# Attention with fp4 feed-forward on eight cores: x1 built from centred parts, its deviation applied after the gate product, tiles 0 and 1 rounded singly, fewer and larger loads, two weight ratios on GpSimd

## The chip, the cores and the metric

The kernel runs on all eight cores of one Trainium2 chip. Each core computes one of the eight batches (512 tokens of 128 channels) and shares nothing with the others. The metric is the device time in microseconds (us) of the slowest core.

## What is computed

For each batch, with `ln` the normalisation of a row to mean 0 and deviation 1:

```
xn  = ln(x)                                    # eps 1e-5
q,k = gelu(xn Wq' + bq) + 0.21, gelu(xn Wk' + bk) + 0.21;   v = xn Wv' + bv
z   = 1 / (q . mean_tokens(k) + 1e-6)          # per token and head, 16 heads of 8 channels
att = rope(q) (rope(k)' v / 512) * z           # linear attention within a head
res = att + xn
x1  = x + ln(res) * gamma + beta               # eps 1e-12
f   = ln(x1)                                   # eps 1e-5
g,u = fp4(f) fp4(Wgate)', fp4(f) fp4(Wup)'     # hidden size 352
h   = silu(g) * u
out = x1 + fp4(h) fp4(Wdown)'
```

`fp4` rounds each block of 16 channels: scale = largest magnitude / 6 (at least 1e-12), the block divided by its scale is rounded to the grid 0, 0.5, 1, 1.5, 2, 3, 4, 6 with its sign, and multiplied by the scale again.

## The kernel before, in words

**Tiling.** The 512 tokens are four tiles of 128 rows, partition by partition. Two tiles are a pair. In the attention part everything goes by pairs; in the hidden part by tiles.

**Order.** Every engine runs one list of steps written out by hand at the end of its block, in that order, and each step waits on counters (semaphores) for its inputs and for the PSUM bank it overwrites. An engine therefore stands still at the first step of its list whose input is late, whatever stands behind it. There are eight PSUM banks, and which product uses which bank is a table at the start.

**The steps, by name.** `in_stats`, `in_norm` (VectorE) with `rstd_of_input` (GpSimd, a power of -0.5) make xn. `turn_xn` (TensorE) and `keep_xn` (ScalarE) transpose it. `project_keys_values`, `project_queries`, `rot_sin`, `rot_cos`, `rot_sum`, `keys_times_values`, `mask_heads` (writes `kv`), `turn_kv`, `q_cos_part`, `q_sin_part`, `out_cos`, `out_sin`, `denominators`, `invert_denominators`, `scale_out` are the attention. `spread_rows` (L864) copies gamma and beta to all partitions by a product with a column of ones, for which it needs the load `norm_row`; ScalarE takes them out of PSUM in `keep_rows` (L701).

**x1 and its rounding.** `add_residual` writes `res` and its row sum; ScalarE squares it (`square_res`), GpSimd makes 1/deviation from that (`rstd_of_res`, L614 and L607); VectorE subtracts the mean and multiplies by gamma (`centre_times_gamma`, L442), then multiplies by 1/deviation and adds x + beta (`add_x1`, L449), with x1's row sum as an extra output. From that sum ScalarE makes x1's squares (`square_x1`, L715) and x1 without its mean (`centre_x1`, L710). Then the largest magnitude of each block is taken (`x_amax`, L317), inverted (`x_recip`, L473), combined with x1's own 1/deviation from GpSimd into a scale (`x_scale`, L466) and an inverse (`x_inv`, L478), and multiplied in (`x_ratio`, L322). All of that goes by pairs.

**Rounding to the grid** is done by TensorE and by float arithmetic: ScalarE squares the ratio (`step`, L726), TensorE adds three products of step, ratio and step into a bank that a one-row product has opened (L970, L979, L981, L983), ScalarE widens the scale (L721, L756), TensorE transposes it (L990), ScalarE takes it out (L740), and VectorE multiplies grid and scale (`..._val`, L330). The letters w, x and h in `w_ratio`, `x_val`, `h_step` say whether it is a weight, x1 or h that is rounded.

**Hidden part.** For each tile: `gate` (L1037), ScalarE's `silu_of` (L764), `up` (L1051), `hid` (VectorE's product of both, L493), `h_amax` (L500), `h_inv` (L504), `h_ratio` (L508), `h_step`, `h_grid`, `h_val` and `down` (L1096). Tiles 0 and 1 have x1 added by TensorE (`residual`, L1086) and are taken out by ScalarE (`keep_y`, L768), tiles 2 and 3 get it from VectorE (`add_y`, L517).

**Warmth.** `keep_warm` (six products ahead of everything) and `stay_warm(12)` (L1103, between `residual(0)` and `x_turn_scale(0)`) are products whose result nobody reads.

**Loads.** SyncE issues, in this order: x of pair 0, x of pair 1, `w_kv` (128 KB), `rope_cos` and `rope_sin` (128 KB each), `params` (80.5 KB), the weights up and down (384 KB), `rope_ch` (512 KB). ScalarE issues the bias row, the gate weight (192 KB) and `norm_row`.

Of the kernel before, what the change touches and what calls it, by code (L numbers as in the profile page):

```python
# [8 lines left out]
P = 128  # L9
# [38 lines left out]
X_SCALE = abs(CENTRED) * FP4_MAX  # L48

WEIGHTS = ("gate", "up", "down")  # L50
PARAM_COLUMNS = P + 2 * HEADS + 1


KEYS_BY_VECTOR = 1

ADDED_BY_VECTOR = (2, 3)
# [3 lines left out]
class Fp4:  # L60
# [29 lines left out]
    def upper_halves(self, buffer, c, at):  # L90

        return buffer[:, c, at:at + P].bitcast(BF16).rearrange("p (n half) -> p n half", half=2)[:, :, 1]

# [4 lines left out]
def build(nc, x, bias_row_in, norm_row_in, w_kv_in, params_in, w_ffn_in, rope_cos_in, rope_sin_in, rope_ch_in, out):  # L98
# [3 lines left out]
    with ExitStack() as ctx:  # L102
# [9 lines left out]
        w_kv_tile = sb("w_kv", [P, 2 * P])  # L112
        w_kv = w_kv_tile[:, :]
        params = sb("params", [P, PARAM_COLUMNS])
        w_q = params[:, 0:P]
        mean_mask = params[:, P:P + HEADS]
        shift_mask = params[:, P + HEADS:P + 2 * HEADS]
        q_bias = params[:, P + 2 * HEADS:]
# [7 lines left out]
        rope_cos = sb("rope_cos", [P, TILES * COUPLES])  # L126
        rope_sin = sb("rope_sin", [P, TILES * COUPLES])
        rope_ch = sb("rope_ch", [P, 2, TOKENS])
        norm_row = sb("norm_row", [1, 2 * P])
        rows = sb("rows", [P, 2 * P])  # L130
        gamma_row, beta_row = rows[:, 0:P], rows[:, P:2 * P]
# [8 lines left out]
        w_ffn = sb("w_ffn", [P, 3, HIDDEN_PAD])  # L140
# [31 lines left out]
        x1 = sb("x1", [P, TILES, P])  # L172
        x1_sum = sb("x1_sum", [P, TILES])
        squares = {k: sb(f"{k}_squares", [P, TILES]) for k in norms[1:]}
        unread = sb("unread", [P, 2 * TILES, P])
        x1_c = sb("x1_c", [P, TILES, P])
        reciprocal = [sb(f"reciprocal{j}", [P, PAIR * P // FP4_BLOCK]) for j in range(PAIRS)]
# [10 lines left out]
        rows_bank = bank[3]  # L188
        query_bank = (bank[3], bank[3])
        key_sum_bank = bank[4]  # L190
        kv_bank = bank[0]
        out_bank = (bank[1], bank[1])
        w_scale_bank = (bank[2], bank[5], bank[6])
        w_grid_bank = (bank[3], bank[0], bank[7])
        x_scale_bank = (bank[5], bank[0])
        x_grid_bank = (bank[1], bank[5])
# [1059 lines left out]
```

## Time and profile before

| | |
|---|---|
| median of 3 runs | 42.0 us (41.92 to 42.28) |
| the profiled execution | 42.24 us |
| its span on the slowest core (5) | 40.5 us; the other cores 39.0 to 39.9 |
| VectorE busy on core 5 | 29.2 us, 72% of the span |
| ScalarE busy | 24.6 us, 61% |
| GpSimd busy | 10.6 us, 26% |
| TensorE busy | 35.6 us, 88% |

The span runs from the first to the last instruction of a core. The run's time is 1.7 us longer than the span of its slowest core: that stands outside what the profile shows. Products are pipelined, so TensorE's busy share is not a measure of its load; the distance from one start to the next is.

### The profile page before, as it was taken

Reading aid. Unit: us, or ns where it says so; the run is one execution under the profiler, and the core shown is the slowest. Engines: PE = TensorE matmul, PEld = TensorE weight load, DVE = VectorE, ACT = ScalarE, POOL = GpSimd, SP = SyncE. Lnnn points to the kernel's source line nnn. Section 1 sums busy time; section 2 is a strip of 40 time slices with the busy share of each in tenths; the row PEclk is TensorE's granted clock in tenths of the full one; section 3 lists DMA queues with packets and bytes.
Section 4 is the critical chain, followed back from the end, with each engine's and each line's share of the span. In section 5 each row is a group of like instructions: output and inputs, shape, how many; then the busy total and the mean of one; then the engine's idle time right before and its main releaser. Section 6 shows DMA issues by size and latency. Waiting matters only on the chain.

```text
span 40.5 us, 833 instructions; the slowest of 8 cores (39.0 to 40.5 us)
## 1 busy us (share of the span) xinstructions
PE 35.6 (88%) x243; PEld 25.1 (62%) x243; DVE 29.2 (72%) x102; ACT 24.6 (61%) x70; POOL 10.6 (26%) x31
## 2 busy tenths in 40 slices
PE   1996999399999999769999999999999999999400
PEld 1221442268699998368787476577866399799200
DVE  1302987500999698999999999999999999592300
ACT  0099100355580499999899799998189757852000
POOL 4789292009700000028054807400000000000000
PEclk9999999999999999999999999999999999999998
DMA  0079897996100000000000000000000000002051
GB/s 0 6 248 101 144 181 189 308 306 280 69 0 0 0 0 0 0 0 8 16 0 8 0 0 0 0 0 0 0 0 0 0 0 0 0 16 61 12 147 39
DMA packets 1880, 2.17 MB, mean 53 GB/s; under 512 B 210, under 2 KB 1620, under 8 KB 1876
## 3 DMA queue, kind: packets, MB, share of 16 engines
q1 hardware_dynamic: 1728, 1.92, 16.8%
q10 hardware_dynamic: 148, 0.20, 3.4%
q8 instruction: 2, 0.03, 0.4%
q14 instruction: 2, 0.02, 0.1%
HBM read 1.85 MB, written 0.26 MB: 52 GB/s over the span
## 4 chain that ended last, share of the span: by engine, by line
PE 65%; DMA 14%; DVE 8%; issue 3%; ACTq 2%; ACT 0%; DVEq 0%
DMA norm_row<-in_norm_row 14%; PE bank L1096 7%; PE bank L990 7%; PE bank L1037 6%; PE bank L1051 6%; PE bank L979 4%; PE bank L877 4%; PE bank L920 4%; PE bank L970 4%; PE bank L1103 4%; PE bank L983 3%; PE bank L981 3%; PE bank L1086 2%; PE bank L957 2%; PE bank L901 2%
## 5 line engine op out<-in xcount | busy, mean ns | idle before, releaser
L869 PE MATMUL bank<-const-bfloat16-1.0 128*1 128x512 bf16 x6 | 2.7, 624 | 0.8 <-PEq L1243 0.8
L857 PE MATMUL bank<-bias_rows,ones 128*128 128x512 f32 x4 | 3.0, 905 | 0.4 <-DMA bias_rows<-in_bias_row 0.4
L1037 PE MATMUL bank<-w_t,xq_t 128*128 128x352 f32 x8 | 3.1, 472 | 0.0
L1051 PE MATMUL bank<-w_t,xq_t 128*128 128x352 f32 x8 | 3.1, 466 | 0.0
L1096 PE MATMUL bank<-w_t,hq_t 128*128 128x128 f32 x24 | 3.1, 278 | 0.0
L740 ACT COPY fh_scale_t<-bank 128x384 f32<-128x384 f32 x4 | 1.8, 477 | 1.8 <-PE bank L990 1.8
L1096 PEld LDWEIGHTS bank<-w_t,hq_t 128*128 128x128 f32 x24 | 2.9, 191 | 0.0
L419 DVE BATCH_NORM_STATS2 stats<-x_in 128x6 f32<-128x128 f32 x4 | 1.0, 284 | 2.5 <-DMA x_in<-in_x 2.5
L857 PEld LDWEIGHTS bank<-bias_rows,ones 128*128 128x128 f32 x4 | 1.2, 324 | 2.3 <-issue 2.3
L775 ACT ACT_TABLE_LOAD x1 | 1.3, 1283 | 2.1 <-DVE bias_rows L519 2.1
L677 ACT COPY xn_t<-bank 128x256 f32<-128x256 f32 x2 | 0.7, 373 | 3.0 <-PE bank L850 3.0
L330 DVE SCALAR_TENSOR_TENSOR hq_t<-bank,fh_scale_t 128x384 f32<-128x384 f32 x4 | 2.1, 554 | 0.5 <-ACT fh_scale_t L740 0.5
L721 ACT ACTIVATE fw_wide_scale<-fw_scale 128x384 f32<-128x384 f32 x3 | 1.5, 518 | 1.6 <-DVE fw_scale L341 1.6
L614 POOL TENSOR_SCALAR res_spread<-res_squares 128x2 f32<-128x2 f32 x2 | 0.4, 224 | 7.5 <-ACT unread L705 7.5
L970 PE MATMUL bank<-rounder_row,lift_row 1*128 1x384 bf16 (+1 forms) x9 | 2.4, 316 | 0.0
L376 DVE SCALAR_TENSOR_TENSOR k_sin<-k,rope_sin 128x128 f32<-128x128 f32 x2 | 0.6, 294 | 2.4 <-ACT k L681 2.4
L983 PE MATMUL bank<-minus_rounder_identity,fh_step 128*128 128x128 bf16 x12 | 2.2, 219 | 0.0
L726 ACT ACTIVATE fh_step<-fh_ratio 128x352 bf16<-128x352 f32 x4 | 2.0, 494 | 0.4 <-DVE fh_ratio L508 0.4
L981 PE MATMUL bank<-off_tie_identity,fh_ratio 128*128 128x128 f16 x12 | 2.2, 219 | 0.0
L979 PE MATMUL bank<-rounder_identity,fh_step 128*128 128x128 bf16 x12 | 2.2, 218 | 0.0
L508 DVE SCALAR_TENSOR_TENSOR fh_ratio<-h,fh_inverse 128x352 f32<-128x352 f32 x4 | 2.1, 520 | 0.1
L500 DVE TENSOR_REDUCE fh_amax<-h 128x22 f32<-128x374 f32 x4 | 2.1, 526 | 0.0
(140 smaller groups left out, 110.4 us busy)
## 6 DMA issues: line engine op xcount, KB each, us to landing
rope_ch<-in_rope_ch SPq DMA_DIRECT2D x1, 512.0 KB, 7.3
w_ffn<-in_w_ffn SPq DMA_DIRECT2D x1, 384.0 KB, 6.6
x_in<-in_x SPq DMA_DIRECT2D x2, 128.0 KB, 3.0
out<-y SPq DMA_DIRECT2D x4, 64.0 KB, 2.0
w_ffn<-in_w_ffn ACTq DMA_DIRECT2D x1, 192.0 KB, 5.5
w_kv<-in_w_kv SPq DMA_DIRECT2D x1, 128.0 KB, 5.7
rope_cos<-in_rope_cos SPq DMA_DIRECT2D x1, 128.0 KB, 5.9
rope_sin<-in_rope_sin SPq DMA_DIRECT2D x1, 128.0 KB, 5.7
```

The source lines that it names most:

```text
L330: nc.vector.scalar_tensor_tensor(out=to, in0=grid[:, 0:f.padded], scalar=LIFT * ROUNDER, in1=f.scale_t[c][:, :], op0=ALU.subtract, op1=ALU ...
L500: nc.vector.tensor_reduce(fh.amax[t], h[:, t], AX.X, ALU.max, apply_absolute_value=True).then_inc(fh.amax_done, 1)
L857: nc.tensor.matmul(key_value_bank[j][:, :], ones[:, :], bias_rows[:, :].unsqueeze(1).to_broadcast([P, PAIR, 2 * P]), start=True, stop=Fals ...
L869: nc.tensor.matmul(warm_bank[0:1, :], nc.const_aps.tensor(1.0, [P, 1], BF16), nc.const_aps.tensor(1.0, [P, 512], BF16), start=True, stop=True)
L970: nc.tensor.matmul(to[:, 0:f.padded], lift_row[:, :], rounder_row[:, 0:f.padded], start=True, stop=False, skip_group_check=True)
L979: nc.tensor.matmul(to[:, at:at + P], step, rounder_identity[:, :], start=False, stop=False, skip_group_check=True)
L981: nc.tensor.matmul(to[:, at:at + P], ratio, off_tie_identity[:, :], start=False, stop=False, skip_group_check=True)
L983: last = nc.tensor.matmul(to[:, at:at + P], step, minus_rounder_identity[:, :], start=False, stop=(at + P == f.padded), skip_group_check=True)
L990: last = nc.tensor.transpose(to[:, at:at + P], f.wide_scale[:, c, at:at + P], identity)
L1037: nc.tensor.matmul(gate_bank[t][:, 0:HIDDEN], xq_t[:, t, :], w_gate_t, start=True, stop=True).then_inc(gate_product, 1)
L1051: nc.tensor.matmul(up_bank[t][:, 0:HIDDEN], xq_t[:, t, :], w_up_t, start=True, stop=True).then_inc(up_product, 1)
L1096: last = nc.tensor.matmul(down_bank[t][:, 0:P], hq_t[:, t, c, :], w_down_t[:, c, :], start=(t in ADDED_BY_VECTOR and c == 0), stop=(c == C ...
```

## The change

x1 is put together from parts that already have mean zero. ScalarE makes x minus its mean (`centre_x`, from the input's moments) and beta minus its mean (`mean_of_beta`, `centre_beta`); `centre_times_gamma` now gives its row sum, and ScalarE subtracts it (`centre_res_gamma`, on the path from `res_gamma` to `add_x1`). So `add_x1` writes the centred x1 at once, blocks of 16 with a seventeenth column that holds a lower bound. x1's own 1/deviation is no longer needed before the rounding: since fp4 scales with its input, the centred x1 is rounded as it is, and 1/deviation is multiplied into `silu_of` as its scale and into `hid`. `x_scale`, `x_inv` and `centre_x1` are gone. The mean of x1, needed at the end, is made on GpSimd (`mean_of_x1`).

Steps on x1 go by units: tile 0, tile 1, tiles 2 and 3. All four tiles get their x1 from `add_y` on VectorE; `residual`, `keep_y` and `stay_warm` are gone. The ratios of the weights up and down are made by GpSimd. Loads are joined: `w_kv` with gate, `params` with both rope tables, up with down; the second half of x is issued by ScalarE, ahead of its other loads. `spread_rows` moves behind the projections. The banks are dealt out anew.

```diff
-ADDED_BY_VECTOR = (2, 3)
+UNITS = ((0,), (1,), (2, 3))
...
         @block.sync
         def _(sp):
-            for j in range(PAIRS):
-                sp.dma_start(pair(x_in, j), pair(x_rows, j)).then_inc(x_loaded[j], 16)
-            sp.dma_start(w_kv, w_kv_in).then_inc(w_kv_loaded, 16)
-            sp.dma_start(rope_cos[:, :], rope_cos_in).then_inc(rope_cos_loaded, 16)
-            sp.dma_start(rope_sin[:, :], rope_sin_in).then_inc(rope_sin_loaded, 16)
+            sp.dma_start(pair(x_in, 0), pair(x_rows, 0)).then_inc(x_loaded[0], 16)
+            sp.dma_start(w_kv_gate[:, :], w_kv_gate_in).then_inc(w_kv_gate_loaded, 16)
             sp.dma_start(params[:, :], params_in).then_inc(params_loaded, 16)
-            sp.dma_start(w_ffn[:, 1:3], w_ffn_in[:, 1:3]).then_inc(ffn_loaded[1], 16)
+            sp.dma_start(w_up_down[:, :, :], w_up_down_in).then_inc(w_up_down_loaded, 16)
             sp.dma_start(rope_ch[:, :, :], rope_ch_in).then_inc(rope_ch_loaded, 16)
...
+            def up_down_amax():
+                dve.wait_ge(w_up_down_loaded, 16)
+                nc.vector.tensor_reduce(flat(fw.all_amax[:, 1:3, :]), fw.blocked(flat(w_up_down[:, :, :])), AX.X, ALU.max,
+                                        apply_absolute_value=True).then_inc(fw.amax_done, 1)
...
                 nc.vector.scalar_tensor_tensor(out=res_gamma[:, t, :], in0=res[:, t, :], scalar=res_mean[:, t:t + 1],
-                                               in1=gamma_row, op0=ALU.subtract, op1=ALU.mult).then_inc(res_gamma_done, 1)
+                                               in1=minus_gamma_rows[:, :], op0=ALU.subtract, op1=ALU.mult,
+                                               accum_out=res_gamma_sum[:, t:t + 1]).then_inc(res_gamma_done, 1)
...
-                nc.vector.scalar_tensor_tensor(out=x1[:, t, :], in0=res_gamma[:, t, :], scalar=rstd["res"][:, t:t + 1],
-                                               in1=x_beta[:, t, :], op0=ALU.mult, op1=ALU.add,
-                                               accum_out=x1_sum[:, t:t + 1]).then_inc(x1_done, 1)
+                nc.vector.scalar_tensor_tensor(out=x1_c[:, t, :, 0:FP4_BLOCK], in0=x_blocks(res_centred[:, t, :]),
+                                               scalar=rstd["res"][:, t:t + 1], in1=x_blocks(x_beta[:, t, :]),
+                                               op0=ALU.mult, op1=ALU.add).then_inc(x1_done, 1)
...
             def hid(t):
                 dve.wait_ge(silu_done, t + 1)
                 dve.wait_ge(up_product, t + 1)
-                nc.vector.tensor_tensor(h[:, t, :, 0:FP4_BLOCK], fh.blocked(silu[:, t, :]), fh.blocked(up_bank[t][:, 0:HIDDEN]),
-                                        ALU.mult).then_inc(h_done, 1)
+                dve.wait_ge(rstd_done["x1"], unit_of(t) + 1)
+                nc.vector.scalar_tensor_tensor(out=h[:, t, :, 0:FP4_BLOCK], in0=fh.blocked(up_bank[t][:, 0:HIDDEN]),
+                                               scalar=rstd["x1"][:, t:t + 1], in1=fh.blocked(silu[:, t, :]),
+                                               op0=ALU.mult, op1=ALU.mult).then_inc(h_done, 1)
...
             def w_ratio(a):   # GpSimd, for a = 1 and 2
+                pool.wait_ge(w_up_down_loaded, 16)
+                pool.wait_ge(inverse_below_tie_done, 1)
+                nc.gpsimd.tensor_tensor(fw.blocked(fw.ratio[:, a, :]), fw.blocked(w_ffn[a]),
+                                        fw.per_block(inverse_below_tie[:, a - 1, :]), ALU.mult).then_inc(w_ratio_done[a], 1)
...
             add_beta()
             set_pads()
+            below_tie()
+            w_ratio(1)
+            w_ratio(2)
             rstd_of_res(0)
+            rstd_of_res(1)
+            mean_of_x1(0)
+            rstd_of_res(2)
+            mean_of_x1(1)
             rstd_of_x1(0)
...
+            def centre_res_gamma(t):
+                act.wait_ge(res_gamma_done, t + 1)
+                nc.scalar.activation(res_centred[:, t, :], res_gamma[:, t, :], ACT.Identity, bias=res_gamma_sum[:, t:t + 1],
+                                     scale=CENTRED).then_inc(res_centred_done, 1)
...
-                nc.scalar.activation(silu[:, t, :], gate_bank[t][:, 0:HIDDEN], ACT.Silu).then_inc(silu_done, 1)
+                act.wait_ge(rstd_done["x1"], unit_of(t) + 1)
+                nc.scalar.activation(silu[:, t, :], gate_bank[t][:, 0:HIDDEN], ACT.Silu, scale=rstd["x1"][:, t:t + 1]
+                                     ).then_inc(silu_done, 1)
```

The lists of steps after the change, with loads and constants left out:

```
ScalarE: keep_xn(0) centre_x(2) keep_xn(1) centre_x(3) centre_x(1) keys(0) centre_x(0) values(0) values(1)
  mean_of_beta keys(1) queries(0) centre_beta w_widen(0) queries(1) w_widen(1) silu_table keep_kv_turned
  keep_gamma w_step(0) w_widen(2) w_step(1) square_res(0) w_step(2) square_res(1) centre_res_gamma(0)
  w_scales(0) square_res(2) centre_res_gamma(1) square_res(3) x_widen(0) w_scales(1) x_step(0) x_scales(0)
  centre_res_gamma(2) square_x1(0) centre_res_gamma(3) x_widen(1) x_step(1) square_x1(1) x_scales(1)
  silu_of(0) x_widen(2) w_scales(2) x_step(2) square_x1(2) x_scales(2) square_x1(3) silu_of(1) ...
VectorE: in_stats in_norm gate_amax rot_sin(0) rot_cos(0) up_down_amax w_scale rot_cos(1) rot_sin(1)
  key_heads rot_sum(1) w_inv q_cos(0) mask_heads w_ratio(0) q_sin(0) invert_denominators(0) q_cos(1) q_sin(1)
  scale_out(0) add_residual(0) invert_denominators(1) mean_of_res(0) add_residual(1) centre_times_gamma(0)
  scale_out(1) mean_of_res(1) add_residual(2) add_residual(3) centre_times_gamma(1) add_x1(0) mean_of_res(2)
  x_amax(0) centre_times_gamma(2) x_recip(0) add_x1(1) x_ratio(0) x_amax(1) w_val(0) centre_times_gamma(3)
  x_recip(1) x_val(0) add_x1(2) x_ratio(1) w_val(1) add_x1(3) x_amax(2) x_val(1) x_recip(2) x_ratio(2)
  hid(0) w_val(2) h_amax(0) x_val(2) h_inv(0) hid(1) h_ratio(0) h_amax(1) h_inv(1) hid(2) h_ratio(1)
  h_amax(2) h_val(0) h_inv(2) hid(3) h_ratio(2) h_amax(3) h_inv(3) h_val(1) h_ratio(3) add_y(0) h_val(2)
  h_val(3) add_y(1) add_y(2) add_y(3)
TensorE, end: ... h_turn_scale(2) h_grid(2) h_turn_scale(3) down(1) h_grid(3) down(2) down(3)
  (before: ... h_turn_scale(3) h_grid(3) down(1) down(2) down(3))
TensorE, start: ... turn_xn(0) open_denominators turn_xn(1) project_keys_values(0) and (1) spread_rows ...
  (before: ... turn_xn(0) spread_rows turn_xn(1) project_keys_values(0) and (1) open_denominators ...)
```

## Rows read from the trace of the kernel before

**Rows 1.** The page, part 4: shares of the chain that ended last.
```profile
DMA norm_row<-in_norm_row 14%; PE bank L1096 7%; PE bank L990 7%; PE bank L1037 6%; PE bank L1051 6%; PE bank L979 4%; PE bank L877 4%; PE bank L920 4%; PE bank L970 4%; PE bank L1103 4%; PE bank L983 3%; PE bank L981 3%; PE bank L1086 2%; PE bank L957 2%; PE bank L901 2%
```

**Rows 2.** Timeline of TensorE, core 5: start us, us, engine, line, tiles, count [idle before].
```profile
3.92 3.04 PE L857 MATMUL bank<-bias_rows,ones 128*128 128x512 f32 x4 [0.37 <-DMA bias_rows<-in_bias_row]
6.79 0.38 PE L850 MATMUL bank<-identity,xn 128*128 128x128 f32 x2
7.84 0.67 PE L864 MATMUL bank<-norm_row,ones_row 1*128 1x256 f32 x2 [0.66 <-DMA norm_row<-in_norm_row]
8.43 0.44 PE L850 MATMUL bank<-identity,xn 128*128 128x128 f32 x2
8.71 1.89 PE L877 MATMUL bank<-w_kv,xn_t 128*128 128x256 f32 x8
```

**Rows 3.** Timeline of VectorE, core 5: the marks between which the sum runs.
```profile
6.39 0.60 DVE L430 TENSOR_SCALAR xn<-x_in,moments,input_rstd 128x128 f32<-128x128 f32 x2 [0.19 <-POOL input_rstd L607]
10.19 0.29 DVE L376 SCALAR_TENSOR_TENSOR k_sin<-k,rope_sin 128x128 f32<-128x128 f32 x1 [2.35 <-ACT k L681]
13.93 0.29 DVE L402 TENSOR_TENSOR kv<-bank,block_mask 128x128 f32<-128x128 f32 x1 [0.19 <-PE bank L920]
33.99 0.53 DVE L508 SCALAR_TENSOR_TENSOR fh_ratio<-h,fh_inverse 128x352 f32<-128x352 f32 x1
37.97 0.29 DVE L517 TENSOR_TENSOR y<-bank,x 128x128 f32<-128x128 f32 x1 [0.39 <-PE bank L1096]
```

**Rows 4.** Windows, core 5: window, its length, busy us of PE, PEld, DVE, ACT, POOL, granted clock.
```profile
13.90:19.50 5.60, 5.08 (x38) 3.96 (x36) 5.36 (x21) 5.44 (x14) 1.16 (x2) 1.00 0.00 1
19.50:24.50 5.00, 5.00 (x51) 3.60 (x50) 4.80 (x25) 4.68 (x19) 1.92 (x4) 1.00 0.02 5
```

**Rows 5.** Timeline of VectorE, core 5: a pair's rounding chain, and one weight's ratio.
```profile
21.57 0.25 DVE L473 RECIPROCAL reciprocal<-fx_amax 128x16 f32<-128x16 f32 x1
21.74 0.28 DVE L466 TENSOR_SCALAR fx_scale<-fx_amax,x_rstd 128x8 f32<-128x8 f32 x2
21.93 0.17 DVE L478 SCALAR_TENSOR_TENSOR fx_inverse<-x_rstd,reciprocal 128x16 f32<-128x16 f32 x1
22.13 0.42 DVE L322 SCALAR_TENSOR_TENSOR fx_ratio<-x_c,fx_inverse 128x256 f32<-128x256 f32 x1
...
24.66 0.55 DVE L322 SCALAR_TENSOR_TENSOR fw_ratio<-w_ffn,fw_inverse 128x384 f32<-128x384 f32 x1
25.13 0.41 DVE L317 TENSOR_REDUCE fx_amax<-x_c 128x16 f32<-128x256 f32 x1
```

**Rows 6.** Timeline, core 5: the end, from the last step to the last value.
```profile
34.55 0.50 ACT L726 ACTIVATE fh_step<-fh_ratio 128x352 bf16<-128x352 f32 x1 [0.39 <-DVE fh_ratio L508]
35.20 0.22 PE L979 MATMUL bank<-rounder_identity,fh_step 128*128 128x128 bf16 x1
35.70 2.24 PE L1096 MATMUL bank<-w_t,hq_t 128*128 128x128 f32 x18
```

**Rows 7.** Timeline of ScalarE, core 5, in the x1 stage.
```profile
16.75 0.20 ACT L783 ACTIVATE table_probe<-ones 128x1 f32<-128x1 f32 x1
26.59 0.45 ACT L764 ACTIVATE silu<-bank 128x352 f32<-128x352 f32 x1
```

**Rows 8.** Timeline of GpSimd and VectorE, core 0: the two engines side by side.
```profile
8.16 1.27 POOL L655 TENSOR_TENSOR x_beta<-x_in,rows 128x512 f32<-128x512 f32 x1 [2.48 <-ACT rows L701]
9.29 0.29 DVE L376 SCALAR_TENSOR_TENSOR k_sin<-k,rope_sin 128x128 f32<-128x128 f32 x1 [2.52 <-ACT k L681]
10.16 0.29 DVE L376 SCALAR_TENSOR_TENSOR k_sin<-k,rope_sin 128x128 f32<-128x128 f32 x1
```

**Rows 9.** The chain of waits, core 5 (start us, us, what): unread products, and one gate product.
```profile
21.38 1.42 PE bank L1103 x12
...
29.18 0.59 PE bank L1037 x2
```

**Rows 10.** One line's instructions (L857), core 0: duration ns min/median/max.
```profile
L857 PE MATMUL bank<-bias_rows,ones x4: 593/1028/1222, 3.5 to 6.2; 128*128 128x512 f32 x4
```

More of the change, by code:

```diff
@@ L525, in _ @@
             in_norm(1)
-            w_amax(0)
+            gate_amax()
             rot_sin(0)
             rot_cos(0)
+            up_down_amax()
+            w_scale()
+            rot_cos(1)
             rot_sin(1)
-            rot_cos(1)
+            key_heads()
             rot_sum(1)
-            w_amax(1)
-            w_amax(2)
-            key_heads()
-            w_scale()
+            w_inv()
+            q_cos_part(0)
             mask_heads()
-            q_cos_part(0)
-            w_inv()
+            w_ratio(0)
@@ L551, in _ @@
+            add_residual(2)
+            add_residual(3)
             centre_times_gamma(1)
             add_x1(0)
+            mean_of_res(2)
+            x_amax(0)
+            centre_times_gamma(2)
+            x_recip(0)
             add_x1(1)
-            scale_out(1)
+            x_ratio(0)
+            x_amax(1)
             w_val(0)
-            add_residual(2)
-            add_residual(3)
-            x_amax(0)
-            mean_of_res(1)
-            x_recip(0)
-            x_scale(0)
@@ L562, in _ @@
-            x_inv(0)
-            x_ratio(0)
-            centre_times_gamma(2)
             centre_times_gamma(3)
+            x_recip(1)
+            x_val(0)
             add_x1(2)
+            x_ratio(1)
+            w_val(1)
             add_x1(3)
-            x_val(0)
-            w_val(1)
-            w_ratio(2)
-            x_amax(1)
-            x_recip(1)
-            x_scale(1)
-            x_inv(1)
+            x_amax(2)
+            x_val(1)
+            x_recip(2)
+            x_ratio(2)
@@ L575, in _ @@
             hid(0)
-            x_ratio(1)
+            w_val(2)
             h_amax(0)
+            x_val(2)
+            h_inv(0)
             hid(1)
-            w_val(2)
-            x_val(1)
-            h_inv(0)
+            h_ratio(0)
             h_amax(1)
-            h_ratio(0)
             h_inv(1)
+            hid(2)
             h_ratio(1)
-            hid(2)
             h_amax(2)
@@ L593, in _ @@
             h_inv(3)
+            h_val(1)
             h_ratio(3)
-            h_val(1)
+            add_y(0)
             h_val(2)
             h_val(3)
+            add_y(1)
             add_y(2)
@@ L980, in close_grid @@
                                      start=False, stop=False, skip_group_check=True)
[L981 removed]
+                    nc.tensor.matmul(to[:, at:at + P], ratios, off_tie_identity[:, :],
                                      start=False, stop=False, skip_group_check=True)
[L983 to L984 removed]
@@ L985, in close_grid @@
-                last.then_inc(f.grid_product, 1)
-            def turn_scale(f, c, to):
-                pe.wait_ge(f.wide_scale_done, c + 1)
-                for at in range(0, f.padded, P):
-                    last = nc.tensor.transpose(to[:, at:at + P], f.wide_scale[:, c, at:at + P], identity)
-                last.then_inc(f.scale_turned, 1)
+                    last = nc.tensor.matmul(to[:, at:at + P], steps, minus_rounder_identity[:, :],
+                                            start=False, stop=(at + P == width), skip_group_check=True)
```

650 lines of the change are left out of this document (358 added, 292 removed).

## The prediction, as it was recorded before the run

> **What bounds the kernel now.** I read the chain of waits first. It runs back from the end almost wholly on TensorE and then, at the front, into one load: the wait for `norm_row` is 14% of the chain [rows 1]. The reader should see two different things there. At the front, on core 5, TensorE has turned the first pair of xn by 7.2 us, the second pair of xn is ready at 6.99 us, and yet `turn_xn(1)` starts at 8.43 us, because `spread_rows` stands ahead of it in the list and its load is late; the first key product starts at 8.71 us [rows 2, 3]. Behind that, the windows show VectorE busy 5.36 of 5.60 us and 4.80 of 5.00 us, with ScalarE at 5.44 and 4.68 [rows 4]. TensorE looks full too, but 1.42 us of it are twelve products that nobody reads [rows 9]. So from 13.9 us on VectorE and ScalarE set the pace together, and TensorE takes over only at the end: after the last `h_ratio` VectorE has 0.53 us of work and then waits for products.
>
> The kernel is therefore four pieces of core 5's span of 40.5 us: front to `rot_sin(0)` at 10.19; then to `mask_heads` at 13.93, 3.74 us; then to the last `h_ratio` at 33.99, 20.06 us; then to the end of the last `add_y` at 38.26, 4.27 us [rows 3]. The last store adds 2.2 us and what lies outside the span 1.7 us; the change leaves both. The profiled run took 42.24 us and the median is 42.0, so I take the difference from the profiled sum and subtract it from 42.0.
>
> **Front.** `spread_rows` moves behind the key products. What held core 5 (1.4 us from xn ready to `turn_xn(1)`) goes; next late is the transposition itself. TensorE is free of the first pair at about 7.2 us, `keep_xn(0)` takes 0.4 us, the key product starts at about 7.7 instead of 8.71: 1.0 us. The new `centre_x` steps stand ahead of `keys(0)`; two of them end before the product is ready, a third delays it by under 0.1 us, so `rot_sin(0)` starts at 9.2. Bound below: the bias row now stands behind half of x in ScalarE's queue. If it lands 0.4 us later, L857 starts 0.4 us later and the gain is 0.6. On cores where `norm_row` was early the gain is about 0.5, but the time is that of the slowest core. Bound above: 1.2 us.
>
> **Loads.** The joined load `w_kv` with gate is issued second, not third; both its parts were there for core 5's first key product at 8.71. I price this at nothing: the cover is the 7.7 us until the first key product, and every us beyond that would cost a full us. `up_down_amax` is moved ahead of `rot_cos(1)`, so it needs its load at 10 us; VectorE's queue would stand behind it.
>
> **Second piece, `rot_sin(0)` to `mask_heads`.** VectorE's steps by their start-to-start distances: two rotations of sine 0.41 each, two of cosine 0.34 each, the sum 0.35, the joined maximum of 768 columns 0.95, `w_scale` 0.15, `key_heads` 0.2, and moved in from the next piece `w_inv` 0.51 and `q_cos(0)` 0.34. That is 4.0, with a wait 4.1 us against 3.74: +0.4. `mask_heads` at 13.3.
>
> **Third piece, to the last `h_ratio`,** 20.06 us before. Out: the two moved steps, 0.85. Out: two weight ratios, 0.47 each (24.66 to 25.13) [rows 5], 0.94. Out: `x_scale` 0.19 and `x_inv` 0.20 for a pair (21.74 to 22.13) [rows 5], twice, 0.78. In: a third unit. It splits one pair in two, so each of the maximum, the inverse, the ratio, the value and the mean pays its fixed part once more, which I take as 0.1 each, as a 16-column inverse takes 0.17 from start to start [rows 5]; with the gaps of short dependent steps 0.8. In: `h_val(1)` stands ahead of the last `h_ratio`, 0.47. The row sum moves from `add_x1` to `centre_times_gamma`: nothing. `hid` with a scale: the same kind of step as a value from PSUM, nothing. Sum 20.06 - 0.85 - 0.94 - 0.78 + 0.8 + 0.47 = 18.8. The last `h_ratio` starts at 13.3 + 18.8 = 32.1, 1.9 us earlier than before.
>
> This assumes that the others keep up. ScalarE: from the end of its table load at 16.9 to the end of `silu_of(1)` at 27.0 it took 10.1 us, almost without a gap [rows 7]. The new list has the same steps there plus `keep_kv_turned`, `keep_gamma` and a third unit, 11.2 us; the table load now ends at 14.2, so `silu_of(1)` ends at 25.4, 1.6 us earlier. `centre_res_gamma` costs no more than `centre_x1` did, but it sits in the path to `add_x1`; the waits that it makes are covered by steps of other tiles. TensorE loses the 1.42 us of unread products and two `residual` steps, which pays for its in-order waits. GpSimd's two ratios: `x_beta` takes 1.27 us for 512 columns [rows 8], so 0.95 each; started at 14.4 they end at 16.3, just ahead of the first `rstd_of_res` at 16.6. Covered by 0.3 us; beyond that they delay `add_x1(0)`.
>
> **Last piece,** 4.27 us before: ratio 0.53, step 0.5, then the nine grid products 35.20 to 35.86, then eighteen down products until 37.95, because `down(1)` stood behind the grid [rows 6]. Now `down(1)` is ahead of it and `down(2)` runs while the value is made: ratio 0.53, step 0.55, grid 0.8, value 0.6, six products and their way out 0.85, `add_y` 0.3: 3.6 us, -0.65.
>
> **Sum.** Last `add_y` ends at 32.1 + 3.6 = 35.7 instead of 38.26: -2.6. A walk through the four lists, step by step with the waits, gives 35.1, since it drops the small stalls that the 20.06 us hold: -3.2. I take -2.7, nearer to the sum, because it goes by measured distances: 42.0 - 2.7 = 39.3 us.
>
> **Rivals.**
> *A: order.* Four lists in lock step with three engines near full; each misjudged wait stands in front of a whole list. Against my sum speak the waits of `add_x1` for GpSimd and ScalarE; for it, that steps of other tiles lie between. Price 0.8 to 1.8: 40.1 to 41.1.
>
> *B: GpSimd and VectorE block each other.* The row on it: on core 0 `x_beta` is on record from 8.16 to 9.43 us, and a VectorE step with two inputs from SBUF starts at 9.29 and takes 0.29 us, as the one at 10.16 with GpSimd quiet does [rows 8]. So no blocking is seen, but over 0.14 us only. If there is blocking, `x_beta` (now beside the rotations) and the two ratios (beside `q_sin`, `q_cos`, `add_residual`) hold VectorE for 0.5 to 0.9 us each: 1.5 to 2.6 in all, 40.8 to 41.9. The Trainium skill ("SBUF — State Buffer", Who interferes with whom) states that a VectorE instruction with two SBUF inputs and a GpSimd instruction that reads SBUF exclude each other, the later one blocking until the first finishes; by that rule this rival is the case, and 41.3 the time.
>
> *C: slower than before: TensorE at its lower speed.* The same 128x512 product took 1.19 and 0.59 us on one core, before and after it had been busy for some us [rows 10], and the granted clock was 1.00 in every window since [rows 4]. The change takes the twelve products away, and the stage between `out_sin(1)` and `gate(0)` now has waits in it. A gate product takes 0.59 us [rows 9]; at half speed each costs 0.6 more. It decides once more than about 2.7 us of TensorE's work runs at half speed while TensorE has no slack, five of the eight gate and up products; half of the hidden part at half speed gives 43 to 44. Against it: no gap of the new order is longer than the 0.66 us that TensorE already sat out before [rows 2].
>
> *D: no gain.* The chip time is that of the slowest of eight cores, and one late joined load (`w_kv` with gate) gives the front back and more: 41.6 to 42.4.
>
> **How the numbers follow.** Forecast (38.4 to 40.0) 0.58; A 0.16; B 0.12; C 0.06; D 0.08. Runs of this kernel differ by up to 0.9%, so 1% (41.6 and 42.4) is about what can be told from no change. Faster: all of the forecast and A, most of B: 0.84. Same: D and a tail of B: 0.09. Slower: C and a little of D: 0.07. The range 38.3 to 41.0 holds the forecast, A and the lower edge of B; below 38.3 even the walk would need a further 0.5 us.
>
> **What would show it.** Front: first L877-type product near 7.7 us, and no wait for `norm_row` ahead of it. `mask_heads` near 13.3, the last `h_ratio` near 32, its distance to the last `add_y` near 3.6. A: VectorE idle over 0.2 us before `add_x1`, `x_val` or `hid(1)`. B: VectorE steps on two SBUF tiles longer than their 0.29 or 0.42 us exactly while GpSimd has a ratio or `x_beta`. C: gate products of 1.2 us, or a granted clock of 0.5 in a window of the x1 stage. I am wrong if the third piece is not shorter than 19.5 us: then what was taken off VectorE was not what set the pace.

## The result, and the profile after

The changed kernel takes 43.69 us (median of 4 runs, 43.57 to 44.17), the kernel before, in the same comparison, 41.96 us (4 runs, 41.55 to 42.28): a ratio of 1.047, 95% interval 1.035 to 1.059. It is slower, where the prediction said 39.3 us and faster. The profiled run took 43.64 us.

The cores, of the changed kernel (the granted clock is 1.000 on all eight):

```profile
core 3: 41.4 us, clock 1.000
core 4: 40.0 us, clock 1.000
core 5: 41.5 us, clock 1.000
core 6: 39.3 us, clock 1.000
```

The other four lie between 39.2 and 40.0. The chip's time is that of cores 3 and 5, and what sets them apart is over before the first `rot_sin(0)` at 10.9 us. The chain that ended last (the page, part 4, core 5):

```profile
PE 49%; DVE 18%; issue 12%; ACT 7%; DMA 6%; POOL 1%; ACTq 1%; DVEq 0%; POOLq 0%
PE bank L951 9%; DMA bias_rows<-in_bias_row 6%; PE bank L1198 6%; PE bank L1084 5%; PE bank L972 4%; DVE fh_ratio L549 4%; DVE q_sin L433 4%; PE bank L1065 3%; PE bank L1074 3%; PE bank L990 3%; PE bank L944 3%; DVE fh_amax L541 2%; PE bank L1076 2%; PE bank L1078 2%; PE bank L1144 2%
```

The wait for `norm_row`, 14% before [rows 1], is gone. In its place stand the bias row's load (6%) and the four products that spread it (L951, 9%, 3.75 us). TensorE at the front, first core 5, then core 6, then core 4:

```profile
2.06 1.49 PE L964 MATMUL bank<-const-bfloat16-1.0 128*1 128x512 bf16 x3
4.08 3.75 PE L951 MATMUL bank<-bias_rows,ones 128*128 128x512 f32 x4 [0.53 <-DMA bias_rows<-in_bias_row]
7.62 0.63 PE L944 MATMUL bank<-identity,xn 128*128 128x128 f32 x2
9.28 2.01 PE L972 MATMUL bank<-w_kv_gate,xn_t 128*128 128x256 f32 x8
...
3.57 2.75 PE L951 MATMUL bank<-bias_rows,ones 128*128 128x512 f32 x4
6.17 0.49 PE L944 MATMUL bank<-identity,xn 128*128 128x128 f32 x2
7.28 1.91 PE L972 MATMUL bank<-w_kv_gate,xn_t 128*128 128x256 f32 x8
...
3.50 3.60 PE L951 MATMUL bank<-bias_rows,ones 128*128 128x512 f32 x4
```

On core 5 the warm-up products (L964) end at 3.55 us, TensorE stands idle for 0.53 us until the bias row lands, and then every product is slow: four bias products in 3.75 us, a pair's transpositions 0.63 instead of 0.4 to 0.5, the first key product at 9.28 instead of 7.28. Core 3 shows the same (4.09, 3.75, an idle time of 0.54). Core 4, with no idle time, is nearly as slow in the bias products (3.60) but not behind them: its transpositions take 0.38 and 0.44 us, its first key product starts at 7.88 and its front is 9.43. The products of L951, core 5, duration ns min/median/max:

```profile
L951 PE MATMUL bank<-bias_rows,ones x4: 1061/1061/1193, 4.1 to 6.8; 128*128 128x512 f32 x4
```

A window of that stretch: length, busy us of PE, PEld, DVE, ACT, POOL, granted clock, DMA share, GB/s.

```profile
4.10:7.80 3.70, 3.70 (x5) 1.53 (x6) 2.90 (x14) 0.13 (x1) 1.44 (x3) 1.00 0.87 213
```

Before, one core had both 593 and 1222 ns for this product [rows 10]. All four now take 1.06 us or more, about twice 0.59, as TensorE's levels of 1.2 and 2.4 GHz are to each other, while the granted clock of the window reads 1.00. I call this half pace. That it is the lower of the two levels is read from the durations alone.

Then the marks on VectorE, core 5, and under them GpSimd beside it:

```profile
10.88 0.29 DVE L419 SCALAR_TENSOR_TENSOR k_sin<-k,params 128x128 f32<-128x128 f32 x1 [3.54 <-ACT k L754]
13.88 0.94 DVE L402 SCALAR_TENSOR_TENSOR k_heads<-params,bank 128x16 f32<-128x16 f32 x1 [0.27 <-PE bank L996]
16.09 0.29 DVE L445 TENSOR_TENSOR kv<-bank,block_mask 128x128 f32<-128x128 f32 x1
16.77 1.06 DVE L433 SCALAR_TENSOR_TENSOR q_sin<-q_t,rope_ch 128x256 f32<-128x256 f32 x1
18.02 0.79 DVE L433 SCALAR_TENSOR_TENSOR q_cos<-q_t,rope_ch 128x256 f32<-128x256 f32 x1
18.73 0.41 DVE L433 SCALAR_TENSOR_TENSOR q_sin<-q_t,rope_ch 128x256 f32<-128x256 f32 x1
35.65 0.51 DVE L549 SCALAR_TENSOR_TENSOR fh_ratio<-h,fh_inverse 128x352 f32<-128x352 f32 x1
39.14 0.35 DVE L559 SCALAR_TENSOR_TENSOR y<-bank,x_mean,x_c 128x128 f32<-128x128 f32 x1 [0.57 <-PE bank L1198]
...
13.52 1.27 POOL L694 TENSOR_TENSOR x_beta<-beta_rows,minus_x 128x512 f32<-128x512 f32 x1 [7.28 <-ACT beta_rows L783]
16.45 2.08 POOL L726 TENSOR_TENSOR fw_ratio<-w_up_down,inverse_below_tie 128x384 f32<-128x384 f32 x2
```

Two `q_sin` of the same shape stand in VectorE's list: 1.06 us while GpSimd runs a ratio, 0.41 us once it is quiet. `key_heads`, 16 columns, takes 0.94 us and ends at 14.82, just after `x_beta` (14.79).

In the prediction's four pieces (core 5; before from [rows 3]; from the first `rot_sin(0)` on, the changed kernel's pieces are the same on every core where no load is late; on cores 2 and 7 one is):

| us | before | predicted | after |
|---|---|---|---|
| front, to `rot_sin(0)` | 10.19 | 9.2 | 10.88 |
| to `mask_heads` (`kv`) | 3.74 | 4.1 | 5.21 |
| to the last `h_ratio` | 20.06 | 18.8 | 19.56 |
| to the end of the last `add_y` | 4.27 | 3.6 | 3.84 |
| sum | 38.26 | 35.7 | 39.49 |

On the six other cores the front is 8.20 to 9.43. So there are two questions: what makes the front of two cores long, and what became of the 1.6 us that the pieces behind it were to give back.

### The profile page after: what moved, and what is told of

Its sections match the earlier page's. It is cut to its first block, busy times and chain, and to the rows that moved or that the text cites. A ratio compares the mean times of both kernels' runs of the same rounds, so it can differ in the third digit from the quotient of the medians.

```text
span 41.5 us, 834 instructions; the slowest of 8 cores (39.2 to 41.5 us)
## 1 busy us (share of the span) xinstructions
PE 36.3 (87%) x228; PEld 24.9 (60%) x228; DVE 29.7 (72%) x100; ACT 25.9 (62%) x78; POOL 15.6 (38%) x46
## 3 DMA queue, kind: packets, MB, share of 16 engines
q1 hardware_dynamic: 1296, 1.98, 17.4%
## 4 chain that ended last, share of the span: by engine, by line
PE 49%; DVE 18%; issue 12%; ACT 7%; DMA 6%; POOL 1%; ACTq 1%; DVEq 0%; POOLq 0%
PE bank L951 9%; DMA bias_rows<-in_bias_row 6%; PE bank L1198 6%; PE bank L1084 5%; PE bank L972 4%; DVE fh_ratio L549 4%; DVE q_sin L433 4%; PE bank L1065 3%; PE bank L1074 3%; PE bank L990 3%; PE bank L944 3%; DVE fh_amax L541 2%; PE bank L1076 2%; PE bank L1078 2%; PE bank L1144 2%
## 5 line engine op out<-in xcount | busy, mean ns | idle before, releaser
L951 PE MATMUL bank<-bias_rows,ones 128*128 128x512 f32 x4 | 3.8, 1094 | 0.5 <-DMA bias_rows<-in_bias_row 0.5
L694 POOL TENSOR_TENSOR x_beta<-beta_rows,minus_x 128x512 f32<-128x512 f32 x1 | 1.3, 1272 | 7.3 <-ACT beta_rows L783 7.3
L1198 PE MATMUL bank<-w_t,hq_t 128*128 128x128 f32 x24 | 3.6, 285 | 0.0
L964 PE MATMUL bank<-const-bfloat16-1.0 128*1 128x512 bf16 x6 | 2.7, 626 | 0.8 <-PEq L1336 0.8
L419 DVE SCALAR_TENSOR_TENSOR k_sin<-k,params 128x128 f32<-128x128 f32 x2 | 0.6, 290 | 3.5 <-ACT k L754 3.5
L854 ACT ACTIVATE silu<-bank,x_rstd 128x352 f32<-128x352 f32 x4 | 2.2, 551 | 0.8 <-PE bank L1144 0.8
L1065 PE MATMUL bank<-rounder_row,lift_row 1*128 1x384 bf16 (+2 forms) x10 | 2.7, 302 | 0.0
L951 PEld LDWEIGHTS bank<-bias_rows,ones 128*128 128x128 f32 x4 | 1.2, 325 | 2.5 <-issue 2.5
L533 DVE SCALAR_TENSOR_TENSOR h<-bank,x_rstd,silu 128x352 f32<-128x352 f32 x4 | 2.2, 556 | 0.5 <-issue 0.5
L794 ACT ACTIVATE unread<-res,res_sum 128x128 f32<-128x128 f32 x4 | 1.6, 397 | 1.2 <-DVE res L478 1.2
```

The lines of the kernel that those rows point to most:

```text
L533: nc.vector.scalar_tensor_tensor(out=h[:, t, :, 0:FP4_BLOCK], in0=fh.blocked(up_bank[t][:, 0:HIDDEN]), scalar=rstd["x1"][:, t:t + 1], in1= ...
L854: nc.scalar.activation(silu[:, t, :], gate_bank[t][:, 0:HIDDEN], ACT.Silu, scale=rstd["x1"][:, t:t + 1]).then_inc(silu_done, 1)
L951: nc.tensor.matmul(key_value_bank[j][:, :], ones[:, :], bias_rows[:, :].unsqueeze(1).to_broadcast([P, PAIR, 2 * P]), start=True, stop=Fals ...
L964: nc.tensor.matmul(warm_bank[0:1, :], nc.const_aps.tensor(1.0, [P, 1], BF16), nc.const_aps.tensor(1.0, [P, 512], BF16), start=True, stop=True)
L1065: nc.tensor.matmul(to[:, 0:width], lift_row[:, :], rounder_row[:, 0:width], start=True, stop=False, skip_group_check=True)
L1198: last = nc.tensor.matmul(down_bank[t][:, 0:P], hq_t[:, t, c, :], w_down_t[:, c, :], start=(c == 0), stop=(c == CHUNKS - 1))
```

## Experiments

**Does a GpSimd step that reads SBUF hold VectorE?** Two kernels made from the one before: each adds two GpSimd steps that nobody reads, behind the weights' inverses.

```
b_pool_reads                                      b_pool_writes
+ pool.wait_ge(fw.inverse_done, len(WEIGHTS))     + pool.wait_ge(fw.inverse_done, len(WEIGHTS))
+ for a in (1, 2):                                + for a in (1, 2):
+     nc.gpsimd.tensor_tensor(idle_out[..],       +     nc.gpsimd.memset(idle_out[:, a - 1, :], 0.0)
+         w_ffn[:, a, :], fw.inverse[a], mult)
```

> The kernel before, with two GpSimd tensor_tensor steps of 128x384 added once the weights' inverses are there; they read SBUF and nobody reads what they write. Blocking theory: VectorE steps with two SBUF inputs that come up while one of them runs (q_sin, w_ratio, add_residual) are held until it ends, so one or two of them show 0.8 to 1.1 us instead of 0.29 to 0.55, and the distance from the first k_sin to the end of the last add_y, 28.07 us in the kernel before, grows by 0.8 to 1.5 us. No-blocking theory: every VectorE step keeps its duration and the distance stays 28.0 to 28.2.

> The same place in the kernel before, but two GpSimd memsets of 128x1024, which write SBUF and read nothing. If it is the reading side that the two engines share: no VectorE step is longer, distance 28.0 to 28.2 us. If any GpSimd step of about 1 us holds VectorE: as with the reading steps, 28.9 to 29.6.

b_pool_reads took 45.18 us and b_pool_writes 44.28 (2 runs each), but the granted clock was below 1.00 on seven cores of the one and on three of the other, so only cores at 1.000 are read. The reading steps, core 6, and the writing steps, core 0:

```profile
14.54 2.00 POOL L671 TENSOR_TENSOR idle_out<-w_ffn,fw_inverse 128x384 f32<-128x384 f32 x2 [4.24 <-DVE fw_inverse L347]
14.65 1.19 DVE L323 SCALAR_TENSOR_TENSOR fw_ratio<-w_ffn,fw_inverse 128x384 f32<-128x384 f32 x1
```
```profile
13.78 1.85 POOL L671 MEMSET idle_out<- 128x1024 f32 x2 [4.21 <-DVE fw_inverse L347]
13.91 0.55 DVE L323 SCALAR_TENSOR_TENSOR fw_ratio<-w_ffn,fw_inverse 128x384 f32<-128x384 f32 x1
```

Beside a reading step `w_ratio(0)` takes 1.19 us; beside a writing one 0.55, the time of such a step before [rows 5]. The distance from the first `rot_sin` to the last `y` is 28.71 us in the first, against 28.07 before, and 28.06 in the second: the 0.64 us that VectorE was held come out at the end whole. I had expected 0.8 to 1.5 us. Only the first of the two reading steps held anything; beside the second VectorE had `invert_denominators` and `scale_out`, each with an input from PSUM, and `scale_out` kept its 0.42 us.

**What does the holding cost in the changed kernel?** From here on "bias first" means that SyncE issues both halves of x, and the bias row stands first on ScalarE's queue.

```
  SyncE:   + for j in range(PAIRS): dma_start(pair(x_in, j), ...)
  ScalarE: - dma_start(pair(x_in, 1), pair(x_rows, 1))
  c_no_reads, with bias first: x_beta and two ratios
  - nc.gpsimd.tensor_tensor(...)
  + nc.gpsimd.memset(idle_out[..], 0.0); nc.gpsimd.memset(<the step's output>, 1.0)
```

> The kernel a_bias_first, with x_beta and the two weight ratios of GpSimd replaced by pairs of memsets of about the same length, so beta, the residual x and the ratios of up and down are left out of what it computes; order and waits are unchanged. Blocking theory: key_heads goes back from 0.94 to 0.24 us, the two held q steps from 1.06 and 0.79 to 0.42, and the distance from the first k_sin to the end of the last add_y falls from 28.61 to 26.8 to 27.2 us. Order theory (the long distance is due to waits of the new lists): it stays above 28.2.

One run, 40.2 us. This kernel leaves beta, the residual x and the ratios of up and down out of what it computes; it only measures their cost. The same VectorE steps as above, core 5:

```profile
11.76 0.24 DVE L404 SCALAR_TENSOR_TENSOR k_heads<-params,bank 128x16 f32<-128x16 f32 x1
13.94 0.42 DVE L435 SCALAR_TENSOR_TENSOR q_sin<-q_t,rope_ch 128x256 f32<-128x256 f32 x1
14.54 0.36 DVE L435 SCALAR_TENSOR_TENSOR q_cos<-q_t,rope_ch 128x256 f32<-128x256 f32 x1
```

`key_heads` is 0.70 us shorter, `q_sin` 0.64, `q_cos` 0.43. The distance falls from 28.61 to 26.94 us: the second piece 4.51 (-0.70), the third 18.60 (-0.96), the last 3.83. The holding costs 1.67 us of the distance. The second piece still is 0.4 over the predicted 4.1; the third is 0.2 under the predicted 18.8.

**The front: what the bias row's place costs.** Bias first alone, and the changed kernel with a longer warm-up (`WARM_UP` 8 and 10 for 6).

> The changed kernel with the loads issued as before in one point: both halves of x by SyncE, so that the bias row is ScalarE's first load again. Theory front: in the changed kernel the bias row waits behind x, TensorE stands still for up to 0.54 us after its warm-up, and on some cores all products up to 9.5 us then run at half speed; with the row first the gap is under 0.4 us on every core, no core has its turn_xn products at half speed, and the slowest core's first key product starts by 8.0 us instead of 9.3: run time 42.0 to 42.8 against 43.7. Theory that the speed on single cores has nothing to do with the gap: one or two cores of eight are slow again, 43.5 to 43.9.

> The changed kernel with eight unread products at the start instead of six, so that TensorE is busy until 4.4 us, past the landing of the bias row at 3.5 to 4.1. Theory front: without a gap no core runs its bias and turn_xn products at half speed for all of their time, slowest first key product by 8.3 us: 42.2 to 43.0. Rival: the bias products are only pushed back by 0.4 to 0.9 us and the slow cores stay: 43.9 to 44.5.

> The changed kernel with ten warm-up products instead of six, so that TensorE is busy until about 5.3 us, past the latest landing of the bias row seen so far (4.97). Gap theory (what costs a core its pace is that TensorE stands idle for half a us just before the bias products): no core takes 3.7 us for the four bias products; each starts them at 5.0 to 5.4, takes 2.0 to 3.0, and turns xn at 0.4 to 0.5 us a pair; first key product 8.0 to 8.5 everywhere, time 42.8 to 43.3 with all cores alike within 1 us. Lateness theory (the late start itself does it, by what else is in flight or by the time since the engine's start): the cores whose row lands late still take 3.7 us, the first key product comes at 9.5 or later there, and the time is 43.7 or more. Distance from the first k_sin to the last y 28.61 in both.

Bias first: 42.16 us, ratio to before 1.002 (0.993 to 1.011), so about 1.5 us of the changed kernel's time is the late bias row. The bias products start at 3.48 to 3.57 on every core, no core is at half pace throughout, and the distance is still 28.61 on the cores without a late load. The slowest front is now 9.25 us, as predicted (9.2), but not for the predicted reason: on core 0 TensorE waits for the joined load. Core 2, the slowest of the eight in this (3.37 us), doubles its pace only at the end:

```profile
3.48 3.37 PE L951 MATMUL bank<-bias_rows,ones 128*128 128x512 f32 x4
6.69 0.38 PE L944 MATMUL bank<-identity,xn 128*128 128x128 f32 x2
```

Core 0's key products:

```profile
7.67 1.99 PE L972 MATMUL bank<-w_kv_gate,xn_t 128*128 128x256 f32 x8 [0.84 <-DMA w_kv_gate<-in_w_kv_gate]
```

Eight warm-up products: 43.1 us in the median, with runs at 42.33 and 42.43 (their ratio to before is 1.008, 0.996 to 1.020) and at 43.77 and 44.08, so it helped in some and not in others; in that of 43.77 the slowest core also had a granted clock of 0.959. In the profiled one, of 44.08 us, seven cores find the row there as the warm-up ends or shortly after (4.00 to 4.33) and take 1.98 to 3.09 us; on core 1 it lands at 4.97, and the first key product starts at 9.71, where I had expected 8.3 at the latest. Core 1 with eight products, and core 0 with ten:

```profile
2.06 2.34 PE L964 MATMUL bank<-const-bfloat16-1.0 128*1 128x512 bf16 x5
4.97 3.75 PE L951 MATMUL bank<-bias_rows,ones 128*128 128x512 f32 x4 [0.57 <-DMA bias_rows<-in_bias_row]
8.51 0.64 PE L944 MATMUL bank<-identity,xn 128*128 128x128 f32 x2
```
```profile
2.06 3.19 PE L964 MATMUL bank<-const-bfloat16-1.0 128*1 128x512 bf16 x7
5.18 2.34 PE L951 MATMUL bank<-bias_rows,ones 128*128 128x512 f32 x4
7.36 0.38 PE L944 MATMUL bank<-identity,xn 128*128 128x128 f32 x2
```

Ten: 42.92 us, ratio 1.023 (1.014 to 1.031), all cores of the profiled run between 39.4 and 40.6. No core waits for the row or is at half pace throughout; the bias products start as late as 5.19 and take 1.98 to 2.34 us. A late start alone therefore doesn't slow TensorE; standing idle just ahead of it goes with the slow cores. That more products stood ahead is a second difference, which this run doesn't separate from the missing idle time; core 1 with eight products was slow all the same. Ten products cost their own time, 0.8 us more than bias first.

**The same load moved in the kernel before.**

```
  b_bias_late: before, with ScalarE issuing pair(x_in, 1) ahead of the bias row
```

> The kernel before, with one load moved as the change moves it: the second half of x is issued by ScalarE, ahead of the bias row, instead of by SyncE. Nothing else differs. Front theory (the bias row behind half of x is what makes cores run their whole front at half pace): on one to three cores the bias row lands 0.5 us or more after TensorE's warm-up products end, those cores take about 3.7 us for the four bias products instead of 2.0 to 3.1, their xn transpositions take 0.6 us a pair instead of 0.4, and their first k_sin comes later than 10.2 us; the time is 0.5 to 1.5 us above before's (42.5 to 43.5), less than in the changed kernel, since there it is a wait for the norm row that sets the slowest core. The norm row is one place further back too, which could add up to 0.5 us of the same sign. Rival (the slow cores belong to other parts of the change: four large loads, the key product's place): no core takes 3.7 us, and the time is before's. The distance from the first k_sin to the last y is 28.07 us in both.

45.41 us (4 runs, 44.71 to 46.49; before 41.93): more than I expected by 2 us. Here the row lands at 4.07 to 5.73 us, and six of eight cores take 3.66 to 3.75 us for the bias products, where I had expected one to three. The slowest, core 7, and core 1:

```profile
5.73 3.75 PE L857 MATMUL bank<-bias_rows,ones 128*128 128x512 f32 x4 [2.18 <-DMA bias_rows<-in_bias_row]
9.27 0.63 PE L850 MATMUL bank<-identity,xn 128*128 128x128 f32 x2
```
```profile
4.68 1.96 PE L857 MATMUL bank<-bias_rows,ones 128*128 128x512 f32 x4 [1.14 <-DMA bias_rows<-in_bias_row]
```

So that one move makes the kernel before slow by itself, and the distance behind it stays at 28.07 us on six cores. It puts the gate weight and `norm_row` one place back too, but on core 7 TensorE waits for neither. On cores 3 and 7 the half pace goes on through the eight key products (3.62 us instead of 1.89), and the distance is 28.9. There the loads are over, so traffic isn't what halves the pace; a window of core 3, columns as above:

```profile
10.00:13.60 3.60, 3.60 (x10) 2.42 (x8) 0.83 (x3) 0.81 (x3) 1.84 (x5) 1.00 0.03 10
```

But cores 1 and 2 sat idle for 1.14 and 0.52 us and still ran at full pace: the idle time makes half pace likely, not certain. Over the profiles of the changed kernel, a_warm8 and this one, nine of eleven cores with 0.5 us or more of it are slow; of the cores with less, none takes 3.66 us or more, though core 4 of the changed kernel comes to 3.60 with no idle time. Why the row lands later here than in the changed kernel (4.09 at most) stays open; the other loads are in another order.

**A version without both costs.** Bias first in each. c_ratio_vector gives the ratios of up and down back to VectorE; c_beta_early brings beta's way forward; c_both does both.

```
  c_ratio_vector: GpSimd - below_tie w_ratio(1) w_ratio(2)
                  VectorE + w_ratio(1) behind q_sin(1), w_ratio(2) behind scale_out(1)
                  ScalarE   w_step(2) moved behind square_res(3)
  c_beta_early:   TensorE   spread_rows moved right behind turn_xn(0), into bank 5
                  ScalarE   all centre_x ahead of keep_xn(0), mean_of_beta behind it,
                            centre_beta behind values(0)
```

> a_bias_first with the ratios of up and down made by VectorE again, one behind q_sin(1) and one behind scale_out(1) (w_step(2) moves behind square_res(3)). Blocking theory: q_sin and q_cos are no longer held (-1.0 us), the ratios cost VectorE 0.94 us, and part of the first one hides in the wait for out_sin: distance 28.2 to 28.6, time equal to a_bias_first within 1%. If GpSimd's ratios were a gain as I had summed: distance 29.5, time 43.

> a_bias_first with gamma and beta spread right behind turn_xn(0) into a bank of their own, the four centre_x steps ahead of keep_xn(0), and beta centred behind values(0), so that GpSimd's x_beta runs beside the joined maximum (one SBUF input) instead of beside key_heads. Blocking theory: key_heads 0.24 us, kv earlier, distance 28.61 to 27.9 us, first k_sin 0 to 0.3 us earlier: 41.2 to 41.8 us. Otherwise no change against 42.16.

> Both edits together: no GpSimd step of over 0.9 us beside a VectorE step with two SBUF inputs. Blocking theory: 27.5 to 27.9 us distance, time 40.9 to 41.5. Order theory: above 28.2, time as a_bias_first.

> The changed kernel with three parts undone: the bias row ahead of x, the ratios of up and down on VectorE, and beta added before the rotations. A second measurement of the same kernel, for a ratio to the kernel before on the same chip. If its 41.04 us stands, the ratio is 0.975 to 0.985; if the chip of the first measurement was the reason, it is 0.99 or more. Distance 27.27 us.

| kernel | us | distance | `rot_sin` to `kv` | to the last `h_ratio` | to the last `y` |
|---|---|---|---|---|---|
| before | 41.96 | 28.07 | 3.74 | 20.06 | 4.27 |
| changed | 43.69 | 28.61 | 5.21 | 19.56 | 3.84 |
| a_bias_first | 42.16 | 28.61 | 5.21 | 19.56 | 3.84 |
| c_ratio_vector | 41.84 | 28.20 | 5.21 | 19.16 | 3.83 |
| c_beta_early | 41.4 | 27.66 | 4.27 | 19.56 | 3.84 |
| c_both | 41.04 | 27.27 | 4.27 | 19.16 | 3.83 |
| c_no_reads | 40.2 | 26.94 | 4.51 | 18.60 | 3.83 |

The second measurement of c_both gives 40.99 us against 41.93, ratio 0.970 (0.957 to 0.982). It beats both kernels. Of the 0.95 us that c_beta_early takes off the distance, 0.70 is `key_heads`, no longer held; the other 0.25 goes with its wait for the key sum, which is gone because `spread_rows` no longer stands between the key products and that sum. With the ratios back on VectorE, two steps of 0.47 us, the third piece is 19.16 us, 0.56 over that of c_no_reads; as GpSimd steps they cost 0.96. `x_beta` in c_both_again, core 4, and what VectorE does meanwhile:

```profile
10.40 1.32 POOL L697 TENSOR_TENSOR x_beta<-beta_rows,minus_x 128x512 f32<-128x512 f32 x1 [4.47 <-ACT beta_rows L783]
...
10.51 0.95 DVE L377 TENSOR_REDUCE fw_amax<-w_up_down 128x48 f32<-128x768 f32 x1
11.56 0.22 DVE L382 TENSOR_SCALAR fw_scale<-fw_amax 128x72 f32<-128x72 f32 x1
11.70 0.46 DVE L411 SCALAR_TENSOR_TENSOR k_cos<-k,params 128x256 f32<-128x256 f32 x1
12.48 0.23 DVE L403 SCALAR_TENSOR_TENSOR k_heads<-params,bank 128x16 f32<-128x16 f32 x1
```

The same GpSimd step lies beside a maximum, which has one input and is not held (0.95 us, the price that the prediction had for it), and `key_heads` is back at 0.23.

## Why the prediction was wrong

The miss is 4.4 us. Of it 3.8 are the pieces of the table: 39.49 against 35.7. The rest is bookkeeping: 0.24 because I subtracted from the median 42.0 and not from the profiled 42.24, 0.14 because I took 2.7 where the sum gave 2.56, 0.17 because the profiled run has 4.15 us beyond the last `add_y` instead of 3.98, and 0.05 between it and the median.

**Front: the step failed, by 1.7 us.** The part about `norm_row` was right: its wait is gone, and where the bias row was in time the front is 8.2 to 9.4 us. What failed is the bound, "If it lands 0.4 us later, L857 starts 0.4 us later and the gain is 0.6". On core 5 the bias products start only 0.16 us later than before (4.08 against 3.92 [rows 2]; 0.34 later on core 3), which by that bound leaves a gain of 0.8. The front became 0.7 us longer instead. I had priced the lateness and had no term for the pace of the products behind it. Core 5's front is 1.45 us longer than core 4's: 0.58 is the later start, 0.10 the bias products, and the rest, 0.77, nearly all the transpositions and what stands between them, still at half pace. The sign was to be had: four equal products took 593 to 1222 ns on one core [rows 10], so at that time the pace was still undecided, and I used the row for the x1 stage alone. The clock that I called 1.00 "in every window since" was read from 13.9 us on [rows 4]; the window at 4.10 above shows that a reading of 1.00 does not exclude half pace either. And on eight cores the time is that of the unluckiest, whether another six gain or not.

**Loads.** The joined load of `w_kv` with gate was priced at nothing. In the profiled run of the changed kernel no product waited for it, but this did not hold elsewhere: with the bias row in time TensorE waited for it for 0.84 us on core 0 of a_bias_first, 0.72 on core 7 of c_beta_early and 1.03 on core 3 of c_no_reads, each the slowest core of its run, with fronts of 9.25 to 9.60 us. So it limits what putting the row first can give. Of the other loads, `up_down_amax` waited 0.26 and 0.53 us on cores 2 and 7 of the changed kernel, as the prediction said that it could; those cores were not the slowest.

**Second piece: 4.1 predicted, 5.21 measured.** 0.70 is `key_heads` held by `x_beta`. The other 0.4 was in c_no_reads too (4.51); 0.27 of it is the wait for the key sum (L996) ahead of `key_heads`. The prediction moved `spread_rows` behind the key products and had no term for its place ahead of that sum; c_beta_early, without it there, has 4.27. The last 0.17 stay open.

**Third piece: 18.8 predicted, 19.56 measured.** The prediction had said that over 19.5 what was taken off VectorE had not set the pace. That reading is not borne out: without GpSimd's reads the piece is 18.60. So the terms of the sum were together worth what they were priced at (no run takes them one by one), and the holding gave 0.96 back. "Covered by 0.3 us" looked at who waits for the ratios' results, and that was right (in a_bias_first GpSimd sits idle 1.90 us ahead of the first `rstd_of_res`); their cost was not in a wait but in the length of VectorE's steps.

**Last piece: 3.6 predicted, 3.84 measured.** The mechanism was right, the size off by 0.24: the last `add_y` still waits 0.57 us for its down products. Ahead of it, in the third piece, `hid` with a scale was priced at nothing and took 556 ns where it had taken 519, and SiLU with a scale, which I had no term for, 551 where it had taken 458. The groups of the changed kernel, core 5: busy us, mean ns, idle before:

```profile
L854 ACT ACTIVATE silu<-bank,x_rstd 128x352 f32<-128x352 f32 x4 | 2.2, 551 | 0.8 <-PE bank L1144 0.8
L533 DVE SCALAR_TENSOR_TENSOR h<-bank,x_rstd,silu 128x352 f32<-128x352 f32 x4 | 2.2, 556 | 0.5 <-issue 0.5
```

**Rival B was the case behind the front, and I gave it 0.12.** It put the price at 1.5 to 2.6 us; 1.67 was measured. The Trainium skill ("SBUF — State Buffer", Who interferes with whom) states the rule: a VectorE instruction with two SBUF inputs and a GpSimd instruction that reads SBUF exclude each other, while a GpSimd instruction that only writes, or a VectorE one with a single SBUF input and outside its two-port modes, is free of it. This case's runs agree: held beside a reading step (1.19 for 0.55), not held beside a writing one (0.55), not held with one input (the maximum, 0.95). The row that I set against it could not carry that weight. On core 0 the overlap was 0.14 us [rows 8]; now `key_heads`, 0.24 us of work, ends at 14.82 and so began by 14.58, while `x_beta` is on record until 14.79. The record of this step thus reaches 0.2 us past the point at which VectorE can go on (about 0.1 for the ratios, by the same subtraction), and an overlap of 0.14 us shows nothing either way. The prediction put the time at 41.3 us if the rule held; bias first, where the holding stands without the late row, took 42.16, and the changed kernel has the late row on top.

**Rival C** had a fitting number (43 to 44) with its place wrong: the x1 stage kept full pace, the front did not. **Rival A** holds for little, such as 0.50 us ahead of `hid(1)`, where TensorE's list is behind. **Rival D** named the right form, one late load on the slowest core. The load that cost most was the bias row; the one it named shows only once that is in time.

## What to carry to other kernels

Before a step goes to an idle GpSimd, read which VectorE steps will run beside it: if it reads SBUF and they have two inputs there, they stand still for it (here for 1.67 us beside 3.35 us of GpSimd's reading steps), unless it lies beside a step with one input. A row that speaks against such a rule must overlap for longer than the records are sharp. And a small load that TensorE's first product waits for goes first on its queue: after an idle 0.5 us there TensorE mostly ran its front at half pace, on whichever core was unlucky (3.7 us for the bias products, where cores with the row in time took 2.0 to 3.6).

## What the runs showed of the hardware

- A VectorE step with two SBUF inputs waits for a running GpSimd step that reads SBUF, even if it has 16 columns: 0.24 us became 0.94. Its record contains the wait, so the view of waits shows none; only the duration does.
- TensorE can run at half pace (1.05 to 1.19 us for a 128x512 product instead of 0.59) under a recorded granted clock of 1.00. Of eleven cores that had been idle for 0.5 us or more ahead of the bias products, nine took 3.66 to 3.75 us for the four, eight of them at half pace in each. What decides for the other two stays open. In b_bias_late it also held for 3.6 us under a DMA share of 3%.
- A 1 KB row issued behind 128 KB on the same queue landed at 4.1 us on two cores of the changed kernel, at 4.97 on one of a_warm8 and at up to 5.73 in b_bias_late; issued first on its queue it was there by 3.6 us in a_bias_first, but on some cores only at 3.68 to 3.92 (c_no_reads, c_beta_early, the kernel before).
